# Fourth LSTM pass: old sums of all four banks through TensorE's identity product

**Trace summary.** How to read it: one execution, slowest core, us unless ns; L and a number is a source line. 1 busy time by engine, 2 the same in 40 slices (tenths; PEclk the granted TensorE clock), 3 DMA queues, 4 the chain that set the end, 5 groups by cost and what they waited for, 6 DMA issues and landing times.

```text
span 1609.2 us, 33486 instructions
## 1 busy us (share of the span) xinstructions
PE 1456.9 (91%) x11845; PEld 1017.5 (63%) x11845; DVE 1045.9 (65%) x2530; ACT 635.2 (39%) x1721; POOL 251.1 (16%) x376
## 2 busy tenths in 40 slices
PE   3699999999499999989999999999999999888886
PEld 3544444444267766767888888887777777655554
DVE  7766666666477777776555555556777777655555
ACT  7701110111245444444333333334555555444443
POOL 0011111111202222241101010101111111111111
PEclk9799999999699999999999999999999999999999
DMA  5011111111878887877777777777899996665663
GB/s 222 21 41 52 52 41 50 52 52 39 320 295 305 302 302 290 305 293 275 274 274 278 272 279 269 280 273 257 319 309 300 308 303 229 205 210 205 218 210 126
DMA packets 103089, 350.41 MB, mean 218 GB/s; under 512 B 11534, under 2 KB 13590, under 8 KB 77456
## 3 DMA queue, kind: packets, MB, share of 16 engines
q1 hardware_dynamic: 103056, 350.02, 61.0%
HBM read 191.91 MB, written 157.29 MB: 217 GB/s over the span
## 4 chain that ended last, share of the span: by engine, by line
PE 55%; DVE 9%; DMA 5%; issue 3%; ACT 1%; SPq 1%; DVEq 0%; ACTq 0%
PE z L1453 26%; PE z L1441 7%; PE z L1442 7%; PE z L1449 7%; DMA e_step<-e_scratch 4%; PE z L1436 3%; DVE gates L1170 2%; PE p_b L1430 2%; DVE gates L1168 2%; PE p_s L1430 2%; DVE ht L1187 1%; DVE z_old L1152 1%; DVE h L1180 1%; ACT gates L1025 1%; DVE z_old L1145 1%
## 5 line engine op out<-in xcount | busy, mean ns | idle before, releaser
L1453 PE MATMUL z<-weights,ht 128*128 128x512 f32 x1904 | 496.2, 404 | 36.7 <-DVE ht L1187 31.0
L1453 PEld LDWEIGHTS z<-weights,ht 128*128 128x128 f32 x1904 | 344.4, 189 | 133.2 <-DVE ht L1187 43.8
L1025 ACT ACTIVATE gates<-z_old 128x384 f32<-128x384 f32 x304 | 157.0, 517 | 304.8 <-DVE z_old L1152 245.9
L1152 DVE TENSOR_TENSOR z_old<-z,z_old 128x512 f32<-128x512 f32 x176 | 112.4, 684 | 176.5 <-PE z L1453 176.5
L1441 PE MATMUL z<-lows,xt 128*128 128x512 f32 x512 | 205.7, 402 | 0.1
L1442 PE MATMUL z<-weights,xt 128*128 128x512 f32 x512 | 200.5, 392 | 0.0
L535 PE MATMUL z<-k_part,u_parts 128*3 128x512 bf16 x2976 | 169.5, 379 | 1.4 <-ACT turned L334 1.4
L547 PE MATMUL z<-turned,v_parts 128*3 128x512 bf16 x2976 | 169.2, 379 | 0.0
L1030 ACT ACTIVATE gates<-cell 128x256 f32<-128x256 f32 x240 | 99.8, 416 | 118.1 <-DVE cell L1175 118.0
L955 POOL TENSOR_TENSOR g_new<-g_old,ht 128x512 f32<-128x512 f32 x54 | 70.2, 1300 | 482.1 <-PE z L1453 482.1
L1436 PE MATMUL z<-weights,xt 128*128 128x512 f32 x496 | 119.8, 394 | 11.6 <-DVE z_old L1145 11.6
(11 more groups left out here) (150 smaller groups left out, 1827.6 us busy)
## 6 DMA issues: line engine op xcount, KB each, us to landing
z_old<-z_scratch SPq DMA_DIRECT2D x88, 1024.0 KB, 4.9
z_scratch<-z_old SPq DMA_DIRECT2D x64, 1024.0 KB, 4.7
z_scratch<-w_raw SPq DMA_DIRECT2D x24, 1024.0 KB, 10.8
g_old<-g_scratch SPq DMA_DIRECT2D x88, 256.0 KB, 3.1
xt_scratch<-xt SPq DMA_DIRECT2D x32, 512.0 KB, 4.9
g_scratch<-g_new SPq DMA_DIRECT2D x56, 256.0 KB, 2.2
turned<-in_x_dram SPq DMA_DIRECT2D x8, 1024.0 KB, 12.1
e_step<-in_x_dram SPq DMA_DIRECT2D x32, 256.0 KB, 2.8
```

What stands on the lines that cost most here:

```text
L1025: nc.scalar.activation(gates[:, b, 0:3, :], opened[:, 0:3, :], ACT.Sigmoid)
L1152: dve.tensor_tensor(z_old[:, j, b, :, :], bank(b), z_old[:, j, b, :, :], ALU.add).then_inc(ph.pre_ready, 1)
L1453: last = pe.matmul(z[:, b, :], ht[:, j, k, :], columns(wh_hi, k, b), start=(starts and k == 0), stop=(k == HB - 1))
```

**Timings so far.**

- median of 3 runs: 1607.51 us (1606.31 to 1611.25)
- profiled execution, time: 1611.0 us
- its span: 1609.2 us
- granted TensorE clock, mean: 0.978
- PE busy: 1456.9 us (91%)
- DVE (VectorE) busy: 1045.9 us (65%)
- ACT (ScalarE) busy: 635.2 us (39%)
- stretch 1387 to 1592 us: PE, DVE, ACT busy: 171.27, 116.40, 94.45 of 205 us

**Task.**

```python
# x: (2, 2048, 512); r: (2, 2048); c: (2, 512)
K = exp(-x / 0.1); K = K / max(K.sum((-2, -1)), EPS)
for _ in range(31):                      # frozen once u no longer changes
    v = c / max(K.T @ u, EPS); u = r / max(K @ v, EPS)
x = x + u * K * v.T                      # Sinkhorn layer
xz = x @ Wx + b                          # LSTM layer, 512 wide, h0 = cond
for t in range(2048):
    z = xz[t] + h @ Wh
    i, f, o, g = split(z, 4)             # sigmoid, sigmoid, sigmoid, tanh
    c_ = sigmoid(f) * c_ + sigmoid(i) * tanh(g)
    h = sigmoid(o) * tanh(c_)
out = x + hs
```

**Modification.** TensorE puts the old sums into all four banks by the identity, that of bank 3 behind the transposition of the first half of h. VectorE's two additions in each step go, and so do the four products (`keep_warm`) whose result nothing reads. ScalarE opens the gates of all four banks from PSUM.

```diff
 def again_step(s, i, j):                      # ScalarE
     for b in range(HB):
-        open_gates(again, s, j, b, 2)
+        open_gates(again, s, j, b, HB)
...
 def again_step(s, i, j, last=False, before=cell):   # VectorE
-    add_old(again, s, i, j, 2, 2)
     scale_cell(again, s, 0, before)
-    add_old(again, s, i, j, 3, 2)
     update_cell(again, s, 0)
     scale_cell(again, s, 1, before)
...
-def keep_warm(count):                         # TensorE
-    for _ in range(count):
-        pe.matmul(p_v[:, :], wh_hi[:, 0, 0:P], wh_hi[:, 0, 0:512], start=True, stop=True)
-
-def again_step(s, i, j, h_from, h_count, gates_from, gates_count, pre_from, pre_count):
+def again_step(s, i, j, h_from, h_count, gates_from, gates_count):
     pe.wait_ge(again.z_in[j], 16 * i + 16)
-    for b in range(2):
+    for b in range(HB):
+        if b == HB - 1:
+            turn_h(again, 0, h_from, h_count + 1)
         pe.wait_ge(gates_from, gates_count + b + 1)
         pe.matmul(z[:, b, :], ident[:], z_old[:, j, b, :, :].rearrange("p g j -> p (g j)"),
                   start=True, stop=False)
-    keep_warm(4)
-    turn_h(again, 0, h_from, h_count + 1)
-    recur_all(again, s, j, lambda: turn_h(again, 1, h_from, h_count + 2), 2,
-              lambda b: pe.wait_ge(pre_from, pre_count + b - 1))
+    recur_all(again, s, j, lambda: turn_h(again, 1, h_from, h_count + 2))
```

More of the change, by code:

```diff
@@ L1570, in again_step @@
                                       start=True, stop=False)
-                        keep_warm(4)
-                        turn_h(again, 0, h_from, h_count + 1)
-                        recur_all(again, s, j, lambda: turn_h(again, 1, h_from, h_count + 2), 2,
-                                  lambda b: pe.wait_ge(pre_from, pre_count + b - 1))
-                    again_step(0, 0, 0, third.h_ready, 2 * L - 2, third.pre_ready, 4 * L - 4, third.pre_ready, 4 * L - 2)
-                    again_step(1, 0, 1, again.h_ready, 0, again.gates_ready, 0, again.pre_ready, 0)
+                        recur_all(again, s, j, lambda: turn_h(again, 1, h_from, h_count + 2))
+                    again_step(0, 0, 0, third.h_ready, 2 * L - 2, third.pre_ready, 4 * L - 4)
+                    again_step(1, 0, 1, again.h_ready, 0, again.gates_ready, 0)
                     steps(pe, 2, REDO, lambda s, i, j: again_step(s, i, j, again.h_ready, 2 * s - 2, again.gates_ready,
-                                                                  4 * s - 4, again.pre_ready, 2 * s - 2))
+                                                                  4 * s - 4))
                     pe.wait_ge(settled_ready, 1)
```

**Predicted.** TensorE's queue was to bound each fourth-pass step: 4.0 + 2.6 + 0.25 + 0.86 = 7.7 us, 0.95 us less, over 24 steps 23 us, giving 1584 us, 8 times in 10 between 1576 and 1592.

**After the run.** Faster: a run takes 1.6% less time than it did.

The kernel after takes 1582.8 us (median of 4 runs, 1579.36 to 1583.88); the kernel before, run beside it, 1607.2 us. The ratio is 0.984, with an interval of 0.9817 to 0.9862.

The account below looks back on a forecast made before the run.

Parts of the forecast that it names:

- the ring: Fourth-pass step: transposition, difference, 16 recurrent products, additions, gates, cell, h set its 8.6 us; without two additions h comes 1.4 us earlier.
- That TensorE would become the limit: In each fourth-pass step, six passes end near 1496.5, h at 1496.1; the transposition starts 1.05 us earlier instead of 1.4.
- The sum: TensorE's fourth-pass step: 4.0 us to first pass, 2.6 six passes, 0.25 transposition, 0.86 bank 3: 7.7 us, 0.95 less.
- The first term: TensorE's time from recurrent start to first identity pass in a fourth-pass step, put at 4.0 us.
- 1584 us: Predicted time of the whole changed kernel, 8 times in 10 between 1576 and 1592 us.
- Bank 3 behind the transposition: Bank 3's two passes (0.86 us) before the recurrent products; these begin about 1.1 us after the transposition instead of 0.96.
- The strongest counter-case: Without idle products TensorE's clock falls, passes double: step about 11 us, kernel about 1665 us; chance of slower 0.04.

**Why the prediction was right.**

**The main cause.** In the old kernel every step of the fourth LSTM pass ran round a ring in which VectorE added the old sums of two banks, 0.68 us each, before ScalarE could open their gates, and TensorE waited 0.84 us for h and 0.52 us for the difference of h that its recurrent products need. The change takes both additions off the ring and fills the waits with identity passes (one bank's product with the identity shows as two passes). A step fell from 8.66 to 7.59 us, and the kernel from 1607.2 to 1582.8 us, a ratio of 0.984. With the addition of bank 3 put back on VectorE, and banks 0 to 2 by the identity, a step took 7.93 us in the mean and the kernel 1590.1 us.

**That TensorE would become the limit.** The prediction said that h would come about 1.4 us earlier, that six passes would not be done by then, and that TensorE's own queue would set the step. Shown: counted from the first identity pass of a step, h is done after 2.08 us instead of 3.59, so 1.5 us earlier; the six passes take 2.57 us; TensorE is busy for 80.00 us of 80, and the chain of waits holds TensorE alone. With four idle products put back into that queue a step grew by 0.93 us and the kernel took 1602.95 us, though VectorE still added nothing. The ring is not far behind: with the addition of bank 3 back on VectorE, h was done 0.79 us later, and the transposition started 0.36 us later, so that some 0.4 us were to spare. The prediction had put that at 0.4 us, too.

**The sum.** The prediction put a step at 7.7 us, the length of TensorE's queue. Measured, with the predicted term behind each: from the recurrent start to the first pass 3.94 us (4.0), six passes 2.57 (2.6), the transposition 0.22 (0.25), bank 3's two passes 0.86 (0.86), in all 7.59. The first term was read with the start of pipelined records, two others rounded up. So the saving was put at 0.95 us a step where 1.07 were measured: 23 us for 24 steps instead of 25.7. The medians lie 24.4 us apart, between the two. That 1584 us came within 1.2 us of the median is thus in part luck. The traces of the old and the new kernel show a further 1.7 us in the first step, where the old kernel's recurrent products had a granted clock of 0.57. Such a fall stands there also in the traces of two other kernels with additions on VectorE (0.57 in the old kernel without its idle products, 0.69 with only bank 3 added by VectorE); with all four banks by the identity all three traces show 1.00. It is one execution of each kernel: whether every execution of the old kernel loses that was not measured.

A pass of the f32 identity product takes 0.43 us, and the two of a bank 0.86 us, for 512 columns; a recurrent product of the same width, in a rounded f32 type, takes 0.23 us (3.23 us for 14). The Trainium skill, "FP8 and Floating Point Precision", section "TensorE Precision Notes", says that true FP32 goes four times through the array; 0.86 against 0.23, 3.7 times as long, agrees with that roughly.

**Bank 3 behind the transposition.** The prediction let the recurrent products begin only about 0.15 us later for these two passes of 0.86 us, as TensorE had idled there for the difference. In the chains of waits the time from the transposition to the recurrent products is 1.08 us after the change and 0.95 before. Shown: with the same products, but these passes ahead of the transposition, a step took 8.42 us and the kernel 1600.66 us. Their place, not only their being there, carries 0.84 us a step of the gain.

**The clock.** The strongest counter-case was that without the idle products TensorE falls to its lower clock and the step's identity passes double, to a step of 11 us. In the changed kernel that did not come about: from 1400 to 1560 us the granted clock is 1.00, with no gap in the queue. Such a fall is real, though, where TensorE waits. Without the idle products alone, additions left on VectorE, the old kernel took 1644.61 us against 1609.55: TensorE waited 1.76 us for h, and the recurrent products behind it began at a granted clock of 0.50, the lower level (1.2 GHz). A step took 10.20 us. There it was the recurrent products that became longer, 5.32 us against 3.74 for the first 14 of a step with a transposition among them, while the identity passes ran at 1.00 (2.4 GHz). No run has the changed kernel at the lower clock, so the 11 us themselves stay untested. The Trainium skill, "TensorE: Matmul & The Clock Gate", section "What's actually happening", has the clock set by how busy the engine has recently been, and at these two levels only; the stretches at 0.50 and at 1.00 agree, and the 0.74 of the stretch from 1483.5 to 1487.5 us is a mean over both, 0.50 from 1484.3 to 1485.3 and 1.00 from 1486.3 to 1487.5.

So the two halves of the change need each other. The idle products dropped alone made the kernel 2.2% slower; all additions moved to TensorE with the idle products kept made it 0.4% faster; both together made it 1.6% faster.

**What to carry to other kernels.**

Where a cheap addition stands on a recurrence's ring and the matrix engine waits in the same ring, work that is dearer on the matrix engine (0.86 us against 0.68) can still shorten the step, until its queue has no gap; from then on the length of that queue is the step, as long as the ring stays the shorter of the two. Place such work behind the product whose result another engine must first turn around: the same passes ahead of it lost 0.84 us a step. And fillers that hold up the clock are to be removed only together with the waits that made them necessary.

**What the runs showed of the hardware.**

The granted clock fell within single steps of 10 us. After waits of 1.76 and 0.52 us with a transposition of 0.44 us between them, it was 0.50 when the recurrent products began (1482.2 to 1483.2 us, and 1492.5 to 1494 in the next step), and 1.00 again at the identity passes 5.6 us later; this is the old kernel without its idle products, whose mean clock was 0.83 from 1440 to 1600 us. With waits of 0.84 and 0.52 us and four idle products the stretch from 1440 to 1500 us of the old kernel showed 1.00. Idle time longer by 0.92 us in a step (1.76 against 0.84) thus cost 1.57 us.
